# x and the weights laid out transposed; the first four heads' stacks projected straight into stack rows, and projections between the lead units

### What does this kernel compute?

```python
q, k, v = proj(Wq, bq), proj(Wk, bk), proj(Wv, bv)      # 16 heads of 8
scores = einsum('bqhd,bkhd->bhqk', q, k) / sqrt(8) + alibi[None, :, None, :]
out = einsum('bhqk,bkhd->bqhd', softmax(scores), v).reshape(B, L, D)
x = layernorm(x + out @ Wo.T + bo)
x_q = mxfp4_pseudo_quant(x, delta_act)                   # blocks of 32
w_q = mxfp4_pseudo_quant(weight, delta_w)
x = layernorm(x + x_q @ w_q.T + bias)
```

### Which lines change?

The host also hands over x transposed, the four weights transposed, and query and key weights whose columns are repeated in the order of the stack rows. One float32 product of 512 columns then gives a quarter of a stack (`project_rows`), and the three parts of each value are formed in place with masks per row: ScalarE rounds the high part and zeroes it where the row's term has none, VectorE subtracts it, and a masked middle part is subtracted to leave the row's own part. Three of the eight quarters are finished on VectorE and ScalarE ahead of the leads, five on GpSimd. Projections of the last three quarters and of the first batch's queries, keys and values stand between lead units. The leads use three PSUM slots where they used four. The feed-forward weight's quantisation moves into the first batch's loop, GpSimd stages the first batch's values in the loop too, and x is no longer transposed on TensorE in any batch.

```diff
+ROW_STACKS = [(1, 0, 0), (0, 0, 0), (1, 0, 1), (1, 1, 0), (1, 1, 1), (0, 1, 0), (0, 0, 1), (0, 1, 1)]
+ROW_BANKS = [0, 2, 1, 0, 1, 0, 1, 0]
+FIRST_ROWS = 3
+STACKS_IN_LEAD = {1: 5, 4: 6, 6: 7}
+QUERIES_IN_LEAD, KEYS_IN_LEAD, VALUES_IN_LEAD = {9: 0, 10: 1}, {12: 0, 13: 1}, {16: 0, 18: 1}
+Q_BIAS, K_BIAS, MASKS = 0, 3, 6
...
-    return (not last, not last, not first, not last, not last, not first and n == 0, not first, False)[h]
+    return (False, not last, not first or n == 0, not last, not last, not first and n == 0, not first, False)[h]
...
+def lead_unit(m):
+
+    if m < PAIRS:
+        return 0, 2 * (m // 8) + (m % 2 ^ 1), m % 8 // 2
+    return 1, max_head(m - PAIRS), (m - PAIRS) // HPS
...
             def load_x(nb):
-                if isinstance(nb, int) and nb == 1:
-                    sp.wait_ge(xT_ready, 2)
-                else:
-
-
-                    sp.wait_ge(scores_ready, (nb - 1) * ROW_EXPS)
-                sp.dma_start(x_in[:, :, :], x[nb, :, :].rearrange("(t p) d -> p t d", p=128)).then_inc(x_loaded, 16)
+
+                sp.wait_ge(v_ready, 2 * nb)
+                sp.dma_start(xT[:, :], xt[nb, :, :]).then_inc(x_loaded, 16)
...
-                tokens = slice(n * L // 2, (n + 1) * L // 2)
-                sp.dma_start(x_in[:, n * KT // 2:(n + 1) * KT // 2, :], x[0, tokens, :].rearrange("(t p) d -> p t d", p=128))\
-                  .then_inc(x_first[n], 16)
-            sp.dma_start(wf, Wf).then_inc(wf_loaded, 16)
...
-            sp.dma_start(spread_sb[:, :, :, :, :], spread).then_inc(spread_loaded, 16)
-            sp.dma_start(edge_spread_sb[:, :, :], edge_spread).then_inc(spread_loaded, 16)
-            sp.dma_start(edge_sb[:, :, :], edge_rows).then_inc(spread_loaded, 16)
+                sp.dma_start(xT[:, n * 512:(n + 1) * 512], xt[0, :, n * 512:(n + 1) * 512]).then_inc(x_first[n], 16)
...
             for n, v in enumerate((bv, bo, bf_)):
                 sp.dma_start(bias_all[:, n, :], v.partition_broadcast(128)).then_inc(consts_loaded, 16)
+            load_consts(slice(1, SLOTS), consts_rest)
+            sp.dma_start(wf, Wf).then_inc(wf_loaded, 16)
+            sp.dma_start(idf[:, :], ident_f).then_inc(consts_loaded, 16)
             sp.dma_start(idb[:, :], ident_b).then_inc(consts_loaded, 16)
-            sp.wait_ge(q_high0, 2)
-            sp.wait_ge(k_high0, 2)
-            sp.wait_ge(prep_v, K_LOW)
             others = slice(HPS, HEADS)
-            for part in range(3):
-                save_part0(0, part, others, q_saved)
-                save_part0(1, part, others, k_saved)
-            load_consts(slice(1, SLOTS), consts_rest)
+            for own, saved in enumerate((q_saved, k_saved)):
+                for part, step in enumerate((1, 3, 4)):
+                    sp.wait_ge(parts_g, own * PARTS + step)
+                    save_part0(own, part, others, saved)
+                if own == 0:
+                    place_shift(0, 0)
...
-            def turn_x(nb, dst, n):
-
-                pe.wait_ge(x_loaded, 16 * nb)
-                for t in range(KT // 2):
-                    mm = nc.tensor.transpose(dst[:, t * 128:(t + 1) * 128], x_in[:, n * KT // 2 + t, :], idf[:, :])
-                mm.then_inc(xT_ready, 1)
+            def turn_weights(dst):
+
+                pe.wait_ge(prep_wf, 1)
+                nc.tensor.transpose(dst[:, 0:128], wf_z, idf[:, :]).then_inc(wf_ready, 1)
 
             def project(nb, dst, n, w, ready):
 
-                pe.wait_ge(xT_copied, 2 * nb + 2)
+                if nb > 0:
...
+            def project_rows(i):
+
+                own, hp, n = ROW_STACKS[i]
+                cols, dst = slice(n * 512, (n + 1) * 512), psum[:, ROW_BANKS[i], :]
+                if own == 0:
+                    pe.wait_ge(w_scaled, hp + 1)
+                nc.tensor.matmul(dst, w_rows_sb[:, hp, own, :], xT[:, cols], start=True, stop=False)
+                if i == 0:
+                    pe.wait_ge(edge_loaded, 16 * 2)
+                nc.tensor.matmul(dst, edge_spread_sb[:, own, :], edge_sb[:, hp, cols], start=False, stop=True)\
+                    .then_inc(rows_ready, 1)
...
+            pe.wait_ge(rows_loaded[0], 16)
+            pe.wait_ge(x_first[0], 16)
+            project_rows(0)
+            project_rows(1)
+            pe.wait_ge(x_first[1], 16)
+            project_rows(2)
+            pe.wait_ge(rows_loaded[1], 16)
+            pe.wait_ge(rows_left, 1)
+            project_rows(3)
+            pe.wait_ge(rows_left, 3)
+            project_rows(4)
+            pe.wait_ge(rows_placed, FIRST_ROWS)
+            pe.wait_ge(k_negated[0], 1)
+            for m in range(LEAD):
+                if m == 8:
+                    pe.wait_ge(rows_placed_g, 3)
+                    pe.wait_ge(k_negated[1], 1)
+                if m == PAIRS:
+                    pe.wait_ge(rows_placed_g, 4)
+                if m == PAIRS + 2:
+                    pe.wait_ge(rows_placed_g, 5)
+                lead_max(m)
+                if m in STACKS_IN_LEAD:
+                    pe.wait_ge(rows_left, STACKS_IN_LEAD[m] - 1)
+                    project_rows(STACKS_IN_LEAD[m])
+                if m in QUERIES_IN_LEAD:
+                    n = QUERIES_IN_LEAD[m]
+                    pe.wait_ge(w_scaled, 3)
+                    pe.wait_ge(rows_left, 7 + n)
+                    project(0, psum[:, 1 - n, :], n, 0, q_ready)
+                if m in KEYS_IN_LEAD:
+                    n = KEYS_IN_LEAD[m]
+                    pe.wait_ge(q_copied, n + 1)
+                    project(0, psum[:, 1 - n, :], n, 1, k_ready)
+                if m in VALUES_IN_LEAD:
+                    n = VALUES_IN_LEAD[m]
+                    pe.wait_ge(k_copied, n + 1)
+                    project_values(0, psum[:, 1 - n, :], n)
             pe.wait_ge(v_copied, 2)
...
-            for m in range(2, LEAD):
-                lead_max(m)
...
+            def row_highs(i):
+
+                own, hp, n = ROW_STACKS[i]
+                act.wait_ge(rows_ready, i + 1)
+                if i >= 4:
+                    act.wait_ge(rows_left, i - 3)
+                nc.scalar.activation(row_high(i), psum[:, ROW_BANKS[i], :], ACT.Identity,
+                                     bias=row_masked[:, 2 * own + hp:2 * own + hp + 1],
+                                     scale=row_sb[:, MASKS + 2 * own:MASKS + 2 * own + 1]).then_inc(rows_high, 1)
+
+            def row_mids(i):
+
+                own, hp, n = ROW_STACKS[i]
+                act.wait_ge(rows_left, i + 1)
+                nc.scalar.activation(row_mid(i), row_left(i), ACT.Identity,
+                                     scale=row_sb[:, MASKS + 2 * own + 1:MASKS + 2 * own + 2]).then_inc(rows_mid, 1)
+
...
+            act.wait_ge(bias_made, 3)
+            row_highs(0)
+            row_highs(1)
+            row_mids(0)
+            row_highs(2)
+            row_mids(1)
+            row_mids(2)
+            row_highs(3)
+            row_highs(4)
...
+            def row_lefts(i):
+
+                own, hp, n = ROW_STACKS[i]
+                bias = (Q_BIAS, K_BIAS)[own] + hp
+                dve.wait_ge(rows_high, i + 1)
+                if i == 7:
+                    dve.wait_ge(rows_placed_g, 1)
+                nc.vector.scalar_tensor_tensor(out=row_left(i), in0=psum[:, ROW_BANKS[i], :], scalar=row_sb[:, bias:bias + 1],
+                                               in1=row_high(i), op0=ALU.add, op1=ALU.subtract).then_inc(rows_left, 1)
+
+            def place_rows(i):
+
+                dve.wait_ge(rows_mid, i + 1)
+                nc.vector.tensor_tensor(row_stack(i), row_left(i), row_mid(i), ALU.subtract).then_inc(rows_placed, 1)
+
...
+            row_lefts(0)
+            row_lefts(1)
+            place_rows(0)
+            dve.wait_ge(rows_placed, 1)
+            nc.vector.tensor_scalar(k_minus[:, 0, :], k_stack[:, 0, 0, 0:512], -1.0, None, ALU.mult).then_inc(k_negated[0], 1)
+            row_lefts(2)
+            place_rows(1)
+            place_rows(2)
+            row_lefts(3)
             for m in range(LEAD):
                 take_lead(m)
-                if m == PAIRS + 1:
+                if m in (0, 2, 5, 7):
+                    row_lefts((0, 2, 5, 7).index(m) + 4)
+                if m == PAIRS - 1:
+                    split_first_shift()
                     shift_turn(0, 0)
...
+                        if first and (h, k) == (0, 8):
+                            scale_weights()
+                        if first and (h, k) == (1, 8):
+                            round_weights()
...
+            def row_mids(i):
+
+                own, hp, n = ROW_STACKS[i]
+                pool.wait_ge(rows_left, i + 1)
+                nc.gpsimd.tensor_scalar(row_mid(i), row_left(i), row_sb[:, MASKS + 2 * own + 1:MASKS + 2 * own + 2], None,
+                                        ALU.mult).then_inc(rows_mid_g, 1)
+
+            def place_rows(i):
+
+                pool.wait_ge(rows_mid_g, i - FIRST_ROWS + 1)
```

(211 more changed lines are left out.)

158 lines of the change are left out of this document (54 added, 104 removed).

### What did one profiled run look like?

How to read it: one execution, slowest core, us unless ns; L and a number is a source line. 1 busy time by engine, 2 the same in 40 slices (tenths; PEclk the granted TensorE clock), 3 DMA queues, 4 the chain that set the end, 5 groups by cost and what they waited for, 6 DMA issues and landing times.

```text
span 740.8 us, 12441 instructions
## 1 busy us (share of the span) xinstructions
PE 675.1 (91%) x4501; PEld 166.2 (22%) x4501; DVE 658.5 (89%) x824; ACT 597.7 (81%) x1144; POOL 194.6 (26%) x350
## 2 busy tenths in 40 slices
PE   8989999999999999999899999999899998899831
PEld 4322212221122221222222221222211121122120
DVE  5288999999999999999999999999999999996387
ACT  4478888888888888888888888898888888889900
POOL 2400120311002415450142414450142113330513
PEclk9558999999999999999999999999999999999965
DMA  2740003332041103342061103342051100000401
GB/s 69 184 113 2 16 16 100 100 93 67 16 115 51 30 16 101 101 101 58 16 143 51 31 17 100 101 100 59 17 115 52 44 2 17 16 16 16 121 21 29
DMA packets 39512, 45.13 MB, mean 61 GB/s; under 512 B 7950, under 2 KB 22421, under 8 KB 39452
## 3 DMA queue, kind: packets, MB, share of 16 engines
q1 hardware_dynamic: 38444, 44.02, 22.3%
q10 hardware_dynamic: 1008, 0.33, 0.2%
HBM read 21.60 MB, written 22.74 MB: 60 GB/s over the span
## 4 chain that ended last, share of the span: by engine, by line
PE 47%; DVE 45%; issue 4%; DMA 2%; ACT 1%; POOL 1%; POOLq 0%; SPq 0%; DVEq 0%; ACTq 0%
DVE neg_max L996 37%; PE psum L545 18%; PE psum L598 16%; PE psum L582 4%; DVE stats L1042 1%; PE psum L615 1%; PE psum L634 1%; ACT probs L949 1%; DVE denom L1015 1%; PE psum L726 1%; PE psum L694 1%; PE psum L727 1%; PE psum L654 1%; DMA denom<-head_outputs 1%; DVE amax L1065 1%
## 5 line engine op out<-in xcount | busy, mean ns | idle before, releaser
L996 DVE TENSOR_REDUCE neg_max<-psum 128x1 f32<-128x1024 f32 x488 | 577.6, 1216 | 32.7 <-PE psum L545 27.9
L949 ACT ACTIVATE probs<-psum 128x512 f32<-128x512 f32 x1024 | 534.1, 607 | 78.4 <-PE psum L582 78.1
L582 PE MATMUL psum<-q_stack,k_stack 53*128 53x512 bf16 x1024 | 331.6, 386 | 2.2
L545 PE MATMUL psum<-k_stack,q_stack 51*128 51x512 bf16 x976 | 290.2, 384 | 30.7 <-DVE neg_max L996 16.7
L598 PE MATMUL psum<-probs,v_stage 128*32 128x512 f32 x2048 | 273.4, 606 | 1.0 <-ACT probs L949 0.8
L545 PEld LDWEIGHTS psum<-k_stack,q_stack 51*128 51x128 bf16 x976 | 56.1, 94 | 340.8 <-DVE neg_max L996 268.2
L1323 POOL TENSOR_TENSOR shift_parts<-neg_max,zeros 128x16 bf16<-128x16 f32 x32 | 7.1, 222 | 389.0 <-DVE neg_max L996 372.4
L582 PEld LDWEIGHTS psum<-q_stack,k_stack 53*128 53x128 bf16 x1024 | 71.6, 93 | 85.1 <-ACT probs L949 80.1
L598 PEld LDWEIGHTS psum<-probs,v_stage 128*32 128x32 f32 x2048 | 40.4, 108 | 70.9 <-issue 56.6
L1350 POOL TENSOR_TENSOR v_stage<-v_full,bias_all 128x32 f32<-128x32 f32 x128 | 27.3, 254 | 5.8 <-DVE k_parts L1206 5.8
L867 ACT ACTIVATE rest<-psum 128x1024 bf16<-128x1024 bf16 (+2 forms) x6 | 4.5, 742 | 25.2 <-PE psum L645 25.2
(11 more groups left out here) (133 smaller groups left out, 351.3 us busy)
## 6 DMA issues: line engine op xcount, KB each, us to landing
head_outputs<-heads_sb SPq DMA_DIRECT2D x32, 256.0 KB, 2.0
q_stack<-query_rows SPq DMA_DIRECT2D x30, 192.0 KB, 4.6
k_stack<-key_rows_scratch SPq DMA_DIRECT2D x30, 192.0 KB, 5.4
query_rows<-q_parts SPq DMA_DIRECT2D x18, 256.0 KB
key_rows_scratch<-k_parts SPq DMA_DIRECT2D x18, 256.0 KB
x_res<-in_x SPq DMA_DIRECT2D x4, 512.0 KB, 7.2
x_in<-in_x SPq DMA_DIRECT2D x3, 512.0 KB, 4.3
numer<-head_outputs SPq DMA_DIRECT2D x3, 512.0 KB, 4.7
```

The source lines that it names most:

```text
L545: mm = nc.tensor.matmul(max_slot(k)[:, kh, :], q_stack[rows, slot, head // 2, q0:q0 + 128], k_stack[rows, slot, head // 2, kh * 512:(kh + ...
L582: nc.tensor.matmul(ring(b, h, "exp", 2 * k + n), k_stack[rows, slot, head // 2, kt * 128:(kt + 1) * 128], q_stack[rows, slot, head // 2, q ...
L949: nc.scalar.activation(probs[:, k, n, :], ring(b, h, "exp", 2 * k + n), ACT.Exp)\
L996: nc.vector.tensor_reduce(neg_max[:, h % 2, column:column + 1], max_slot(k), op=ALU.max, axis=AX.XY, negate=True).then_inc(max_taken, 1)
```

### How fast was the old version?

| what | value |
|---|---|
| time, median of 3 | 745.16 us (744.57 to 745.41) |
| the profiled execution's own time | 742.62 us |
| its span | 740.8 us |
| busy: TensorE, VectorE, ScalarE, GpSimd | 675.1, 658.5, 597.7, 194.6 us |
| chain that ended last: TensorE, VectorE | 47%, 45% of the span |
| granted TensorE clock, mean | 0.951 |

### Faster or slower?

Faster: a run takes 0.61% less time than it did.

| | before | changed |
|---|---|---|
| time, median of 11 runs each | 744.36 us | 739.36 us |
| ratio, 95% interval | | 0.9939 (0.9925 to 0.9953) |
| the profiled execution's time, its span | 742.62, 740.8 us | 739.49, 737.7 us |

The change makes the kernel about 0.6% faster.

A forecast was written before the change was run, and what follows sets the result against it. It took TensorE and VectorE as almost equally full in the loop, and the start as paced by VectorE at 2.4 GHz or TensorE at 0.50. Sum: 745.2 - 7 - 3 + 1 + 2, about 738 us; range 729.5 to 744.5.

The forecast's parts named there:

- The leads begin near 13 us, 14 earlier: In the start: without spreading and the feed-forward weight's chain ahead, the leads begin near 13 us, 14 earlier.
- Of these 14, about 7 reach the loop: Loop start: projections between leads cost TensorE time; gain 13 at 2.4 GHz, 3 at granted 0.50, 7 expected with clock partway.
- Transposes of x gone, 3 us: In the loop: turning x goes, 4.2 us of TensorE, of which 3 were counted as gain.
- Weight arithmetic on VectorE, 1 us: In the loop: about 2 us of weight arithmetic moves onto VectorE, of which 1 was counted as loss.
- A wait of 2 to 3 us for GpSimd in the second half: Second half: GpSimd stages 16 value tiles ahead of the next shift split; VectorE waits some 2 to 3 us, 2 counted.
- The strongest way to the other side: Start wholly at 1.2 GHz, loop no earlier, GpSimd's new waits longer than turns saved: about 747 us; slower given 0.06.

### Why was the prediction right, and where it was right by luck?

The prediction said 738.0 us and faster; measured were 739.36 against 744.36, a ratio of 0.9939. It forecast a gain of 7.2 us; the medians differ by 5.0 and the two profiled executions by 3.1. So the forecast gain was 2.2 us too large, and the time came within 1.4 us because the kernel before measured 0.8 us less than the 745.2 from which the sum counted.

**The main cause.** The kernel is faster because its loop starts 6.3 us earlier, at 43.52 where it was 49.78: the first lead unit runs at 13.5 us in place of 27.5, with no spreading and no weight quantisation ahead of it (what each of the two is worth was not measured apart). Set reduction against reduction, the lead (how far the changed kernel is ahead of the kernel before) is 6.1 us at the loop's start, 6.7 eight reductions later, and 0.25 at the end of the first batch. Of these 6.4 us that are lost, 3.1 go in one wait of VectorE for GpSimd in the second half and 0.3 behind it, where the clock was at 1.2 GHz; about 2.4 go where VectorE has the weight's arithmetic, and 0.5 where TensorE transposes the weight in the third half. The missing transposes of x bring 1 us back in each of two later batches, and the tail adds 0.9.

**The leads begin near 13 us, 14 earlier: right.** They begin 14.0 us earlier.

**Of these 14, about 7 reach the loop: right in size (6.3), only in part in cause, so partly luck.** The prediction put the loss on TensorE's work between the leads at a clock that falls partway; at 2.4 GHz it had the loop start near 36. In the profiled execution the clock stayed at 2.4 GHz until about 40 us, and the loop still started at 43.5. The 24 lead units took 30 us, from 13.5 to 43.5, where before they and the shift's way took 22. Three things stand in them, of which only the first was in the prediction.

- TensorE runs nine more products between the units, 1.05 us each at 2.4 GHz, and the short products that fill in the bias rows of three of them, 0.32 each: 10.4 us. From 25 to 35 us it was never idle.
- GpSimd forms the parts of five quarters, 1.56 + 1.16 us each, and a negation of 1.49 us. The ninth lead unit waited 2.28 us for the third quarter. The prediction had no term for this chain. With the middle parts left out on GpSimd the loop started 3.35 us earlier and the kernel took 735.98 us; with them moved to ScalarE, which was then busy 4.63 of the 5 us from 20 to 25, the kernel took 738.45 us, no different from the changed kernel.
- VectorE's two instructions that split the first shift took 1.97 and 0.94 us for 16 columns, and TensorE idled up to 1.8 us behind them. Each ended as the running GpSimd instruction ended:

VectorE's timeline and, below it, GpSimd's, of the changed kernel (start us, us, engine line op):

```profile
34.48 1.97 DVE L1212 CAST shift_parts<-neg_max 128x16 bf16<-128x16 f32 x1
36.48 0.94 DVE L1214 TENSOR_TENSOR shift_parts<-neg_max,shift_parts 128x16 bf16<-128x16 f32 x1
```

```profile
34.28 2.13 POOL L1360 TENSOR_TENSOR q_parts<-rest,q_parts 128x1024 bf16<-128x1024 f32 x1
36.36 1.04 POOL L1354 CAST k_parts<-k_full 128x1024 bf16<-128x1024 f32 x1
```

The cast ends at 36.45, GpSimd's subtraction at 36.41; the second VectorE instruction ends at 37.42, GpSimd's cast at 37.40. In two other runs, where the cast began only about 1 us before the end of GpSimd's subtraction, it took 1.07 and 1.00 us, and again ended 0.03 us behind it; so it is not slow in itself. VectorE's lead reductions, which read PSUM, took 0.69 us beside GpSimd instructions of the same kinds, as in the kernel before, where GpSimd was idle. The Trainium skill, on the page SBUF — State Buffer, section SBUF: two separate sides, says that VectorE and GpSimd share a port pair as an exclusive lock: of a GpSimd instruction and a VectorE instruction in a two-port mode or with two SBUF inputs (the latter only against a GpSimd instruction that reads SBUF), the one that starts first has the pair for its whole length, and the other is blocked. The trace agrees with the blocking, within 0.05 us at both ends; the second instruction has two SBUF inputs, and which mode the cast ran in no run here shows. What this wait costs the kernel stays open: with the split moved to GpSimd the kernel took 738.79 us, no different from the changed kernel, but the clock fell in the leads of its profiled execution.

**Transposes of x gone, 3 us: a little over.** In batches 1 and 2 the lead grows by 0.98 us each across the half in which x was turned; in the first batch's own half it grows by 0.55 from the first to the ninth reduction, and what the second turn there brings can't be told from the weight's arithmetic beside it.

**Weight arithmetic on VectorE, 1 us: under.** The scaling takes 1.5 us between two reductions in the first half, and the rounding costs 0.4 of the lead in the second. TensorE idles behind the scaling (busy 1.33 of the 3 us from 58 to 61), the granted clock is 0.51 from 61 to 64, and the lead falls from 6.7 to 4.7 us over the first half. That the last 0.5 of this comes from the clock is argued; no run took the scaling out. The weight's transpose, which moved into the loop too, had no term; the 0.5 us lost in the third half falls together with it.

**A wait of 2 to 3 us for GpSimd in the second half: right.** VectorE comes to the third half's shift before GpSimd has split it, because GpSimd stages 16 value tiles first. The wait measured 3.01 us, and with the clock that fell behind it the lead went from 4.3 us to 0.9 by the start of the third half. With the staging put behind the shift's split, and nothing else changed, the kernel took 735.65 us, a ratio of 0.9884 to the kernel before where the changed kernel has 0.9939. Two lines in the wrong order take away almost half of what the change could bring.

**The strongest way to the other side,** a start at 1.2 GHz throughout that gains nothing, did not come. But it is not out of reach: in the profiled execution of another run, with the same instructions up to there, the granted clock was 0.52 from 25 to 30 us, and its loop started at 44.55. Why the runs of one kernel spread over 4 us was not traced.

### What carries over to other kernels?

Work that is moved off the start still runs somewhere: look for the engine that gets it, and for what stands behind it in that engine's queue, as here the next half's shift behind 3.4 us of staging that nobody needed yet. A term that comes out right can have the wrong cause, so set each instruction of a loop against its twin in the other trace; where the difference steps, there is a cause. To test whether an engine holds a stage, take its work away rather than move it to another engine, which may then be nearly full.

### What did the runs show of the hardware that was not expected?

- A VectorE instruction over 16 columns took 1.97 us while a GpSimd instruction ran, 1.00 us in another run where only 1.0 us of the GpSimd instruction was left, and each of the two steps of the same split took 0.22 us on GpSimd.
- GpSimd's TENSOR_SCALAR with one multiplication and a bfloat16 result took 1.56 us for 512 columns, while its clip with two operations on float32 took 1.04 us for 1024 columns.
- The same instructions met a granted clock of 1.00 in one execution and 0.52 in another, from 25 to 30 us, behind the same 2.28 us of an idle TensorE.
